# A gated state recurrence with a feed-forward block: the decayed state of half 0 is added in PSUM by an identity matmul, and the glue is rescheduled

## The diff under test

The outer product of half 0 is written to a PSUM bank of its own, and TensorE adds `bS` to it there by a matmul with the identity that accumulates (`start=False`). Half 1 keeps its addition on VectorE. The order of VectorE's operations within a step changes and has three places for glue in place of two. TensorE's glue is cut into pieces of mostly six matmuls that stand between the steps' identity matmuls. ScalarE does gate, up and gelu 512 columns wide. GpSimd makes `bS` of half 0 a step ahead. The feed-forward block works on chunk `k-3`, so one more turn is run behind the recurrence.

```diff
-        TURNS = range(-3, NC + 3)
+        TURNS = range(-3, NC + 4)
...
+        SQ, Z, F, A, X0, X1, K0, K1 = range(8)
+        pre = [PS[:, A, 0:half_cols].rearrange("p (i j) -> p i j", j=N),
+               PS[:, X1, half_cols:2 * half_cols].rearrange("p (i j) -> p i j", j=N)]
+        outer = [pre[0], outer_b]
...
 # GpSimd, each step
-                        decay(0, k, p)
-                    pool_between(p, k)
-                        decay(1, k, p)
-                        if k or p:
-                            state_q(k * CH + p - 1)
+                        decay(1, k, p)
+                        if g:
+                            state_q(g - 1)
+                        if g + 1 < T:
+                            decay(0, *divmod(g + 1, CH))
+                    pool_between(p, k)
...
 # ScalarE, each step
-                        keep(0, k, p)
                         if v > 1:
                             squash(1, v - 1)
+                    act_between(p, k)
                         squash(0, v)
                         keep(1, k, p)
-                    act_between(p, k)
+                        if v < T:
+                            keep(0, *divmod(v, CH))
...
 # VectorE, each step
                         product(0, k, p)
-                            outer_product(1, g - 1)
+                            add_decayed(g - 1)
                         retrieve(0, k, p)
-                            add_decayed(1, g - 1)
-                        outer_product(0, g)
                     dve_between(p, 0, k)
-                        add_decayed(0, g)
+                        outer_product(0, g)
                             blend(1, g - 1)
                     dve_between(p, 1, k)
                         product(1, k, p)
+                    dve_between(p, 2, k)
+                        retrieve(1, k, p)
                         blend(0, g)
-                        retrieve(1, k, p)
+                        outer_product(1, g)
...
 # TensorE
+            def add_decayed(g):
+                pe.wait_ge(bS_ready[0], g + 1)
+                pe.wait_ge(outer_ready[0], g + 1)
+                nc.tensor.matmul(tile_of(A, 0), ident[:, :], bS[:, HALF[0]].rearrange("p i j -> p (i j)"), start=False,
+                                 stop=True, skip_group_check=True).then_inc(pre_ready[0], 1)
...
+            SUM_Q_AT = {1: (0, 4), 2: (4, 10), 3: (10, 14), 4: (14, 20), 5: (20, 25), 6: (25, 31), 7: (31, 32)}
+            H1_AT = {7: (0, 4), 8: (4, 10), 9: (10, 14), 10: (14, 16)}
+            H2_AT = {11: (0, 6), 12: (6, 12), 13: (12, 16)}
+            PROJECT_AT = {13: (0, 2), 14: (2, 8)}
...
             for k in TURNS:
-                if real(k - 1):
-                    sum_q(k - 1)
-                if real(k - 2):
-                    transpose_x1n(k - 2)
-                    gate_up(k - 2)
...
+                for p in range(CH):
+                    if real(k):
+                        add_decayed(k * CH + p)
+                    pe_between(p, k)
```

More of the change, by code:

```diff
@@ L23, in sandwich @@
     SR = 4
-    XR = 5
+    XR = 7
     X1R = 3
@@ L136, in sandwich @@
         PS = ctx.enter_context(nc.psum_tensor("PS", [P, 8, 512], F32))
[L142 to L161, removed]
+        SQ, Z, F, A, X0, X1, K0, K1 = range(8)
         def tile_of(bank, i):
             return PS[:, bank, i * P:(i + 1) * P]
+        half_cols = HI * N
+        outer_b = PS[:, X1, 0:half_cols].rearrange("p (i j) -> p i j", j=N)
+        pre = [PS[:, A, 0:half_cols].rearrange("p (i j) -> p i j", j=N),
+               PS[:, X1, half_cols:2 * half_cols].rearrange("p (i j) -> p i j", j=N)]
+        U = [PS[:, X0, 0:half_cols].rearrange("p (i j) -> p i j", j=N),
+             PS[:, X1, 2 * half_cols:3 * half_cols].rearrange("p (i j) -> p i j", j=N)]
+        outer = [pre[0], outer_b]
+        wins = PS[:, X0, 3 * P:3 * P + NB]
+        kn_bank = [PS[:, K0 + par, :].rearrange("p (t j) -> p t j", j=N) for par in range(2)]
+        sq_acc = tile_of(SQ, 0)
+        sq_a = tile_of(SQ, 1)
+        sq_b = tile_of(SQ, 2)
+        psY = tile_of(SQ, 0)
+        psO = tile_of(SQ, 0)
+        psX = tile_of(Z, 0)
+        psKQ = PS[:, Z, 0:KQ]
+        psV = tile_of(Z, 0)
+        psBeta = tile_of(Z, 1)
+        psR = PS[0:3 * NB, Z, 2 * P:3 * P]
+        psT = tile_of(Z, 0)
+        HALF = [slice(h * HI, (h + 1) * HI) for h in range(2)]
         ident_loaded = sem("ident_loaded")
@@ L206, in sandwich @@
         kn_staged = sem("kn_staged")
-        router = sem("router")
+        ge_ready = sem("ge_ready")
+        gt_ready = sem("gt_ready")
+        wins_ready = sem("wins_ready")
+        lmax_ready = sem("lmax_ready")
+        lgap_ready = sem("lgap_ready")
+        lgap_rec_ready = sem("lgap_rec_ready")
+        lexp_ready = sem("lexp_ready")
+        lsum_ready = sem("lsum_ready")
+        usum_ready = sem("usum_ready")
+        soft_ready = sem("soft_ready")
+        lsrec_ready = sem("lsrec_ready")
+        uw_ready = sem("uw_ready")
+        usum_e_ready = sem("usum_e_ready")
+        urec_ready = sem("urec_ready")
+        w_ready = sem("w_ready")
         less_half_ready = sem("less_half_ready")
@@ L249, in sandwich @@
         x1nT_ready = sem("x1nT_ready")
[L250 to L258, removed]
+        gate_psum = sem("gate_psum")
+        up_psum = sem("up_psum")
+        up_ready = sem("up_ready")
+        gate_tanh = sem("gate_tanh")
+        gate_ready = [sem(f"gate_ready{q}") for q in range(2)]
+        u_ready = [sem(f"u_ready{q}") for q in range(2)]
+        h1_psum = sem("h1_psum")
+        g1_ready = sem("g1_ready")
+        h2_psum = sem("h2_psum")
+        g2_ready = sem("g2_ready")
         o_psum = sem("o_psum")
@@ L373, in _ @@
                         sync.dma_start(dst, src).then_inc(loaded, 16)
-                if k >= 0 and real(k + 3):
-                    load_x(k + 3)
+                if k >= -1 and real(k + 1):
+                    load_kn(k + 1)
+                if real(k + 4):
+                    load_x(k + 4)
                 if real(k + 1):
@@ L515, in pool_between @@
[L515 to L520, removed]
-                    inv_sqrt(NORM_IN, k + 3)
-                if real(k - 1):
-                    if p == 12:
[L524 to L528, removed]
+                        residual(k - 2)
@@ new lines, in pool_between @@
+                    if p == 5:
+                        inv_sqrt(NORM_X1, k - 2)
+                if real(k + 3) and p == 2:
+                    inv_sqrt(NORM_IN, k + 3)
+                if real(k - 3) and p in (3, 4):
+                    up_product(p - 3, k - 3)
+                if real(k + 1) and p == 6:
+                    refill(k + 1)
+                if real(k + 2):
+                    if p == 10:
+                        key_norms(0, k + 2)
+                    if p == 12:
+                        key_norms(1, k + 2)
+                    if p == 14:
+                        keys_normalized(k + 2)
@@ L529, in pool_between @@
+                if real(k - 4):
+                    if p == 11:
+                        inv_sqrt(NORM_O, k - 4)
+                    if p == 13:
+                        result(k - 4)
+                if real(k - 1) and p == 15:
+                    inv_sqrt(NORM_Y, k - 1)
                 if (k, p) in SCALE_AT:
@@ L662, in act_between @@
+                if real(k - 3):
+                    if p == 2:
+                        gate(k - 3)
+                    if p == 3:
+                        copy_up(k - 3)
+                    if p == 11:
+                        gelu(g1, h1_psum, g1_ready, k - 3)
+                    if p == 14:
+                        gelu(g2, h2_psum, g2_ready, k - 3)
+                if real(k + 3) and p == 5:
+                    norm_apply(NORM_IN, xn[:, :], x_in[:, (k + 3) % XR], xn_ready, k + 3)
                 if real(k + 2):
-                    if p == 1:
-                        norm_apply(NORM_IN, xn[:, :], x_in[:, (k + 2) % XR], xn_ready, k + 2)
@@ L690, in act_between @@
[L690 to L694, removed]
-                    if p == 15:
-                        tanh_beta(k + 2)
-                if k == 0 and p in (12, 13, 14, 15):
-                    scale_h1(p - 12)
+                    if p == 6:
+                        silu_tanh(k + 2)
+                    if p == 9:
+                        stage_kq(k + 2)
+                        square_keys(k + 2)
@@ new lines, in act_between @@
+                    if p == 10:
+                        stage_v(k + 2)
+                        tanh_beta(k + 2)
+                    if p == 13:
+                        router_tanh(k + 2)
+                if real(k + 1) and p == 4:
+                    stage_r(k + 1)
+                if real(k - 1) and p == 8:
+                    sq_tanh_of(k - 1)
+                if real(k - 4) and p == 12:
+                    norm_apply(NORM_O, on[:, :], psO, on_ready, k - 4)
+                if (k, p) in ((1, 2), (1, 3), (1, 11), (1, 14)):
```

(179 more changed lines are left out.)

404 lines of the change are left out of this document (172 added, 232 removed).

## The program it belongs to

```python
def step(S, inp):
    logits_t, k_t, v_t, beta_t, q_t = inp
    _, idx = jax.lax.top_k(logits_t, 2)
    mask = jnp.zeros_like(logits_t).at[rows, idx].set(1.0)
    sm = jax.nn.softmax(logits_t, axis=-1)
    uw = mask * sm
    uw = uw / (uw.sum(-1, keepdims=True) + 1e-08)
    kn = k_t / (jnp.linalg.norm(k_t, axis=-1, keepdims=True) + 1e-06)
    delta = v_t - jnp.einsum('bnij,bnj->bni', S, kn)
    outer = delta[..., :, None] * kn[..., None, :]
    S_upd = jnp.tanh(beta_t[..., None] * S + outer)
    w = uw[..., None, None]
    S_new = (1.0 - w) * S + w * S_upd
    Sq = jnp.einsum('bnij,bj->bni', S_new, q_t)
    block_out = Sq * (Sq * jax.nn.sigmoid(Sq))
    return S_new, jnp.einsum('bn,bnd->bd', sm, block_out)

# _attn: silu(x @ W_in.T), projections to logits, k, v, beta, q, scan of step, @ W_out.T
# _ffn:  silu(x@w1)*(x@w2) -> gelu(@h1) -> gelu(@h2) -> @w3, hidden width 512
x = x + _layernorm(_attn(_layernorm(x)))
x = x + _layernorm(_ffn(_layernorm(x)))
```

## Baseline

| | before |
|---|---|
| profiled execution, its own time | 1369.02 us |
| its span | 1367.2 us |
| mean granted TensorE clock | 0.811 |
| TensorE matmul busy | 879.2 us, 64% |
| VectorE busy | 1273.3 us, 93% |
| ScalarE busy | 845.4 us, 62% |
| GpSimd busy | 1005.9 us, 74% |
| first and last start of the reduction L738 | 22.1 and 1310.8 us |
| TensorE in 724 to 726 us | no matmul, granted clock 1.00 |
| TensorE in 728 to 730 us | busy 0.78 us, granted clock 0.50 |

### Its profile

One profiled execution on the slowest core, in us unless ns is written; L12 is line 12 of the kernel. 1 busy time (PEld: TensorE's weight loads), 2 busy tenths in 40 slices (PEclk: granted clock), 3 DMA queues, 4 the chain that ended last, 5 costly groups with the idle time before them and its releaser, 6 DMA issues.

```text
span 1367.2 us, 27085 instructions
## 1 busy us (share of the span) xinstructions
PE 879.2 (64%) x5760; PEld 809.9 (59%) x5760; DVE 1273.3 (93%) x6371; ACT 845.4 (62%) x2856; POOL 1005.9 (74%) x2108
## 2 busy tenths in 40 slices
PE   2156677667667666666766766776666676676666
PEld 1045566556657656656755655665656576566566
DVE  5899999999999999999999999999999999999941
ACT  4556666666666666666666666666666666666631
POOL 4788778777777777777877777777777777777731
PEclk9967788887788878778878787877887887887778
DMA  4111111101111111111110111111011111011000
GB/s 148 51 29 31 33 31 31 21 21 32 33 33 32 24 24 23 34 33 32 32 21 20 32 33 34 31 31 20 21 33 33 32 31 24 15 31 31 5 5 4
DMA packets 163125, 41.44 MB, mean 30 GB/s; under 512 B 135312, under 2 KB 152976, under 8 KB 162960
## 3 DMA queue, kind: packets, MB, share of 16 engines
q1 hardware_dynamic: 162960, 39.71, 13.4%
HBM read 28.46 MB, written 9.11 MB: 27 GB/s over the span
## 4 chain that ended last, share of the span: by engine, by line
DVE 53%; PE 19%; issue 11%; POOL 10%; SPq 3%; ACT 2%; DMA 1%; POOLq 0%; DVEq 0%
PE PS L1014 17%; DVE S L762 16%; DVE delta L738 12%; DVE Pk L732 9%; DVE PS L751 6%; DVE PS L744 5%; POOL Pq L416 4%; POOL bS L425 3%; POOL nrm L462 2%; DVE gate_t L798 1%; SPq L292 1%; DVE cmv L786 1%; DVE bo L775 1%; PE PS L1044 1%; POOL x L442 1%
## 5 line engine op out<-in xcount | busy, mean ns | idle before, releaser
L425 POOL TENSOR_TENSOR bS<-S,vb_ring 128x128 f32<-128x128 f32 x1024 | 417.0, 407 | 210.5 <-DVE S L762 201.3
L556 ACT ACTIVATE PS<-PS 128x128 f32<-128x128 f32 x1024 | 266.7, 262 | 412.1 <-DVE PS L751 411.1
L551 ACT ACTIVATE G<-S,r_ring 128x128 f32<-128x128 f32 x1024 | 408.6, 399 | 19.1 <-DVE S L762 15.9
L416 POOL TENSOR_TENSOR Pq<-S,q_ring 128x256 f32<-128x256 f32 x512 | 376.0, 734 | 1.0 <-DVE S L762 1.0
L762 DVE SCALAR_TENSOR_TENSOR S<-PS,r_ring,G 128x128 f32<-128x128 f32 x1024 | 354.1, 346 | 13.9 <-ACT PS L556 12.4
L1014 PE MATMUL PS<-Pq,ident 128*128 128x128 f32 x2048 | 309.8, 327 | 61.7 <-POOL Pq L416 61.6
L1014 PEld LDWEIGHTS PS<-Pq,ident 128*128 128x128 f32 x2048 | 303.7, 241 | 68.7 <-POOL Pq L416 68.7
L751 DVE TENSOR_TENSOR PS<-PS,bS 128x128 f32<-128x128 f32 x1024 | 301.8, 295 | 11.6 <-POOL bS L425 4.7
L744 DVE TENSOR_TENSOR PS<-delta,PS 128x128 f32<-128x128 f32 x1024 | 297.8, 291 | 0.2
L732 DVE TENSOR_TENSOR Pk<-S,PS 128x128 f32<-128x128 f32 x1024 | 289.5, 283 | 3.7 <-issue 0.8
L738 DVE TENSOR_REDUCE delta<-Pk 128x4 f32<-128x132 f32 x1024 | 291.1, 284 | 0.0
(11 more groups left out here) (93 smaller groups left out, 1057.5 us busy)
## 6 DMA issues: line engine op xcount, KB each, us to landing
q_ring<-q_scratch SPq DMA_DIRECT2D x32, 256.0 KB
kn_ring<-kn_scratch SPq DMA_DIRECT2D x32, 256.0 KB, 2.9
vb_scratch<-vb_st SPq DMA_DIRECT2D x32, 128.0 KB, 4.7
vb_ring<-vb_scratch SPq DMA_DIRECT2D x32, 128.0 KB, 2.1
bo_own<-bo SPq DMA_DIRECT2D x256, 8.0 KB, 1.8
x_in<-x_dram SPq DMA_DIRECT2D x32, 64.0 KB
kn_scratch<-kn_st SPq DMA_DIRECT2D x128, 16.0 KB
out_dram<-o_st SPq DMA_DIRECT2D x32, 64.0 KB
```

Source lines behind the costliest of these rows:

```text
L416: nc.gpsimd.tensor_tensor(Pq[:, c % 2, :, s, :].rearrange("p j i -> p i j"), S[:, g % SR], q_ring[:, c % 2, s].unsqueeze(1).to_broadcast([ ...
L425: nc.gpsimd.tensor_tensor(bS[:, HALF[h]], S[:, (g - 1) % SR, HALF[h]], vb_ring[:, c % 2, 1, HALF[h], s].unsqueeze(2).to_broadcast([P, HI, N]),
L551: nc.scalar.activation(G[:, HALF[h]], S[:, (g - 1) % SR, HALF[h]], ACT.Copy, scale=r_ring[:, c % 2, 1, s:s + 1]).then_inc(G_ready[h], 1)
L556: nc.scalar.activation(U[h], pre[h], ACT.Tanh).then_inc(U_ready[h], 1)
```

## On the chip

Change in run time: +2.0%.

The changed kernel takes 1398.65 us (median of 4 runs, 1395.98 to 1400.91) against 1370.41 us for the kernel before on the same chip: ratio 1.0205, 95% interval 1.0182 to 1.0227. It is slower by 28 us. The spans of the two profiled executions are 1399.1 and 1367.2 us.

A forecast was written before the change was run, and what follows sets the result against it. VectorE was taken to bound the recurrence: 512 steps of 2.40 us (2.38 plus 0.02 of waits) make 1229 us, plus 22 us before and 56 plus about 15 us behind: 1322 us, range 1285 to 1362 us.

The forecast's parts named there:

- VectorE alone: VectorE's operations in a recurrence step: 2.52 us minus 0.20 us for half 0's addition plus 0.06 us for dependent pairs, 2.38 us.
- The loop through TensorE: Half 0's loop in each step: 1.11 us from outer product to blend plus 1.15 us back, 2.26 us without glue.
- Waits for other engines: Recurrence steps waiting behind TensorE's six glue matmuls, ScalarE's wide glue or GpSimd: 0.02 us added per step.
- The clock: TensorE, with work in every step, loses its long idle stretches and most of the half clock that follows them; no size.
- The strongest way to slower: TensorE's clock still falls: TensorE at 2.9 us in half of the steps, kernel about 1440 us; chance of slower 0.10.
- The ends: Outside the recurrence: 22 us before it; behind it 56 us as now plus about 15 us for one more feed-forward pass.

## Review

### Why the prediction was wrong

Predicted were 1322 us, faster by 48 us; measured were 1398.65 us, slower by 28 us. The main cause is double. The addition of half 0 now runs through TensorE, and that loop takes 2.41 us where a plain step took 2.37 us before, so such steps could gain nothing. On top of it come waits: two pieces of glue (the small operations of the other stages, placed between the steps) in bad places, 33.4 us with both moved, and matmuls at half clock, 15 us where they were mended. Point by point:

**VectorE alone.** It was said that without one of ten operations per step, and with 0.06 us for dependent pairs that now stand side by side, VectorE would need 2.38 us per step on average. The figure held, its terms in part by luck. With the identity matmul left out (tanh of the outer product alone) and the two pieces of glue moved, the mean step is 2.371 us and the kernel takes 1307.32 us. But a step with only one or two small pieces of glue needs 2.28 us, against 2.36 us where the addition is back on VectorE in the same order. The operation taken away is worth only 0.08 us there, not 0.20, since a third dependent gap of 0.12 us opened, where 0.08 us had been counted for such a gap. Over all steps it is worth 0.14 us (1415.7 us with the addition on VectorE, 1345.3 us with neither addition nor identity matmul), and part of that is a collision with GpSimd that the added operation caused in one step of sixteen.

**The loop through TensorE: the step that failed first.** It was said to take 2.26 us and to fit "just inside 2.38 us". The size was off: from the outer product's issue to the blend it takes 1.23 us, not 1.11 (TensorE starts after 0.44 us where 0.34 was taken from the handover to ScalarE, and one matmul with its load takes 0.46 us where 0.41 was taken), and back 1.18 us, not 1.15: 2.41 us. And the comparison was of unlike things: the 2.38 us are an average with glue, the loop was counted without. A step with hardly any glue must be held against 2.28 us, and there a loop of 2.26 us would have left 0.02 us of room. As a loop of 2.41 us is longer than the 2.37 us that such steps took before, the work taken off VectorE could bring nothing in them. With both collisions and the slow clock at the turn of a chunk mended the kernel takes 1356.03 us, with the identity matmul left out besides 1307.32 us: the loop costs some 49 us, 15 of them in the first four chunks, where TensorE's half clock makes it longer still.

**Waits for other engines: the step that turned a gain into a loss.** 0.02 us per step were put down for TensorE's, ScalarE's and GpSimd's glue in the way. The mean step is 2.546 us (chunks 4 to 30), and 2.449 us with the two collisions and the clock at the turn mended: these alone are 0.10 us. The main part is two collisions of 0.60 and 0.45 us per chunk of 16 steps. A router operation on 128 x 4 elements takes 0.71 us when it meets a GpSimd product, and ends with it; and ScalarE holds half 0's tanh behind a normalization that waits for VectorE. With only these two moved the kernel takes 1365.3 us, 33.4 us less, and just under the kernel before (ratio 0.9958, 0.9943 to 0.9974). That is more than the whole loss of 28 us; about 27 of the 33.4 us lie in the steps of the two collisions, and the rest in the first two steps of a chunk, where matmuls at half clock were met less often.

The first collision in the trace: the router operation started at 412.64 us, 0.06 us behind the GpSimd product, and ended at 413.35 us, the product at 413.32 us. The Trainium skill, page SBUF — State Buffer, section Who interferes with whom, says that a VectorE tensor_scalar whose operands meet certain conditions can enter a mode in which it and a GpSimd instruction exclude each other, and that the one issued later waits for the whole of the other. The trace does not show the mode, but by that rule the router operation would end just behind the product, and it does. With a GpSimd power operation on one element per partition the rule did not show: the same router operation ran in 0.16 us within the 0.57 us of that one, and there the measurement decides.

**The clock.** It was said that TensorE, with work in every step, would lose most of its half-clock stretches. This held in the main: the mean granted clock rose from 0.811 to 0.934. What is left sits in two places. In the last step of a chunk TensorE has only the identity matmul (busy 0.46 us in 690 to 692 us), the clock falls to 0.57 in the next two microseconds, and in about two thirds of the chunks the first two steps wait for matmuls at half clock. Six matmuls without use, added in that last step, took 15 us off (1383.71 us). And in the first four chunks 37 of 64 identity matmuls took mostly 0.77 us in place of 0.46, and the steps 2.71 us: an estimate of 11 us, read from the trace and not taken away by any run. The strongest way to slower that was named, a half clock in half of all steps with 1440 us (by its own terms 1450: 256 steps of 0.50 us more), came only in part: 15 and about 11 us.

**The ends.** 22 us before the recurrence were left as they were; they became 30.1 us. In the trace the value-and-beta store is issued at 19.6 us in place of 13.0, behind the reload of the keys, and the first refill waits for it; this was not tested. Chunks 0 to 3 took 8.8 us more than before; the half clock there, estimated above, is enough to explain it. With the identity matmul left out they took 156.9 us in place of 172.4. The 15 us for one more turn at the end did not come: 57.2 us in place of 56.4.

### What to carry to other kernels

When an operation moves from a saturated engine to an idle one inside a recurrence, add up the whole loop with two handovers, and hold it against a step of the same kind (one with little glue against one with little glue), not against the average. An operation in a chain of dependent ones also fills a gap: in such steps taking it away gave 0.08 us of its 0.20. Then look at fixed phases: in a schedule that repeats itself, a collision of two engines' operations comes in every period, and a table of the period by step shows it (the collisions in two of sixteen steps cost about 27 us, nearly as much as the change lost). Look at the first periods by themselves: here TensorE had less glue in the first four chunks, and its matmuls took 0.77 us in place of 0.46.

### What the runs showed of the hardware

- A VectorE tensor_scalar on 128 x 4 elements took 0.71 us (mean 643 ns over 32) behind the start of a GpSimd tensor_tensor and ended within 0.03 us of it; moved, its mean is 165 ns. When the phase changed, another tensor_scalar on 128 x 4 elements went from 210 to 685 ns. A tensor_scalar on 128 x 1 elements took 0.20 us inside a GpSimd tensor_tensor of 0.72 us.
- A VectorE operation on 128 x 128 elements follows a product, reduction or outer product that it does not depend on at 0.20 us; a reduction follows the product that it depends on at 0.32 us. Behind a blend it is 0.26 and 0.37 us.
- From the start of a VectorE operation on 128 x 128 elements to the start of the matmul that waits for it 0.44 us passed, to the start of a ScalarE operation that waits for it 0.32 us (tanh of half 1 at 700.45, the addition before it at 700.13).
- After a step of 2.4 us with one float32 matmul in it (granted clock 1.00, busy 0.46 of 2 us) TensorE's granted clock was 0.57 in the next 2 us; in 9 of 28 chunks the matmul behind such a step still took 0.46 us. With seven matmuls in that step the clock stayed at 1.00. The Trainium skill, page TensorE: Matmul & The Clock Gate, section What's actually happening, says that the throttled state is the default and that activity releases it; these windows agree.
